# Axial attention with its row passes first and its local convolution moved to sixteen small TensorE tiles

### Which function is being tuned?

```python
v = group_norm(x)                       # 32 groups
q = v @ Wq.T + bq
k = (v @ Wk.T + bk) * 32 ** -0.5
v = v @ Wv.T + bv
lepe = depthwise_conv_5x5(v, Wlepe) + blepe          # 25 taps, one weight per channel and tap
# 8 heads of 32 channels
attn_w = softmax(einsum('bhqnd,bhknd->bhnqk', qr, kr) + mask_w)   # along each row
v1     = einsum('bhnqk,bhknd->bhqnd', attn_w, vr)
attn_h = softmax(einsum('bqwnd,bkwnd->bwnqk', qr, kr) + mask_h)   # along each column
out    = einsum('bwnqk,bkwnd->bqwnd', attn_h, v1)
x = x + (out + lepe) @ Wo.T + bo
```

### What does the change do?

Passes now run block 0 rows, block 1 rows, block 0 columns, block 1 columns. The turned values have two buffers, and the next pass's values are turned in eight groups between the items of a pass; a row pass writes its result over V. The copies of Q and K move to fixed items, and `QT` holds the turned Q of block 0. The products have two pairs of PSUM banks instead of one, the scores two banks instead of three. VectorE copies the turned probabilities out of PSUM, but for every second item of the column passes, which ScalarE keeps.

The local taps leave VectorE and the axial stage. All 25 become matmuls of 32 x 32 diagonal tiles, sixteen positions of the array in turn (four channel groups by four pixel chunks), in four sets within the linear stage. A set sums in four PSUM banks; ScalarE and VectorE add the bias into a stage, and sixteen DMAs bring the pieces to their place in the image.

```diff
-TAPS_ON_TENSOR = (CENTRE, 2, 7, 17, 22, CENTRE - 1, CENTRE + 1)
-LOCAL_BESIDE_LINEAR = 5
+TAP_ORDER = (CENTRE,) + tuple(t for t in range(LT) if t != CENTRE)
+CHUNKS_AT_ONCE = P // HD
+SETS = CB * NCH // CHUNKS_AT_ONCE
+SET_AFTER = (19, 27, 35, 42)
...
+        self.eye = n.sb("eye_folded", [P, HD])
+        self.diag = n.sb("w_diagonal", [P, CB, LT, HD])
+        self.stage = n.sb("local_aside", [P, HPB, CH])
+        self.ps = n.ps("ps_local", [P, HPB, CH])
...
+    def diagonals(self, dve):
         for b in range(CB):
-            for i, t in enumerate(TAPS_ON_TENSOR):
-                pool.tensor_scalar(self.diag[:, b, i, :], ident[:, :], self.w[:, b, t:t + 1], None,
-                                   ALU.mult).then_inc(self.diag_ready, 1)
-    def chunk_on_tensor(self, pe, b, c):
-        k = b * NCH + c
+            dve.tensor_tensor(self.diag[:, b, :, :], self.eye[:, :].unsqueeze(1).to_broadcast([P, LT, HD]),
+                              self.w[:, b, :].unsqueeze(2).to_broadcast([P, LT, HD]), ALU.mult).then_inc(self.diag_ready, 1)
...
+    def taps(self, pe, k):
+        b, h = divmod(k, SETS // CB)
         if k == 0:
-            pe.wait_ge(self.diag_ready, CB * len(TAPS_ON_TENSOR))
+            pe.wait_ge(self.diag_ready, CB)
         else:
-            pe.wait_ge(self.begun, k)
-        for i, t in enumerate(TAPS_ON_TENSOR):
-            dy, dx, y0, y1, x0, x1 = tap_area(c, t)
-            mm = pe.matmul(padded(self.ps[:, :], SIDE)[:, y0 - c * ROWS:y1 - c * ROWS, x0:x1], self.diag[:, b, i, :],
-                           padded(self.V_[:, b, :], SIDE)[:, y0 + dy:y1 + dy, x0 + dx:x1 + dx],
-                           start=i == 0, stop=i == len(TAPS_ON_TENSOR) - 1)
+            pe.wait_ge(self.taken_act, HPB // 2 * k)
+            pe.wait_ge(self.taken_dve, HPB // 2 * k)
+        for t in TAP_ORDER:
+            for r in range(HPB):
+                rows = slice(r * HD, (r + 1) * HD)
+                for j in range(CHUNKS_AT_ONCE):
+                    c = h * CHUNKS_AT_ONCE + j
+                    dy, dx, y0, y1, x0, x1 = tap_area(c, t)
+                    mm = pe.matmul(padded(self.ps[j * HD:(j + 1) * HD, r, :], SIDE)[:, y0 - c * ROWS:y1 - c * ROWS, x0:x1],
+                                   self.diag[rows, b, t, :],
+                                   padded(self.V_[rows, b, :], SIDE)[:, y0 + dy:y1 + dy, x0 + dx:x1 + dx],
+                                   start=t == TAP_ORDER[0], stop=t == TAP_ORDER[-1], tile_position=(r * HD, j * HD))
...
+    def take_act(self, act, k):
+        act.wait_ge(self.summed, k + 1)
+        if k:
+            act.wait_ge(self.placed, 16 * HPB * CHUNKS_AT_ONCE * k)
+        for r in range(HPB // 2):
+            act.activation(self.stage[:, r, :], self.ps[:, r, :], ACT.Identity,
+                           bias=self.bias[:, k // (SETS // CB), r:r + 1]).then_inc(self.taken_act, 1)
...
+    def place(self, sp, k):
+        b, h = divmod(k, SETS // CB)
+        sp.wait_ge(self.taken_act, HPB // 2 * (k + 1))
+        sp.wait_ge(self.taken_dve, HPB // 2 * (k + 1))
+        for r in range(HPB):
+            for j in range(CHUNKS_AT_ONCE):
+                c = h * CHUNKS_AT_ONCE + j
+                sp.dma_start(self.L[r * HD:(r + 1) * HD, b, c * CH:(c + 1) * CH],
+                             self.stage[j * HD:(j + 1) * HD, r, :]).then_inc(self.placed, 16)
...
+                for k in range(SETS):
+                    local.place(sp, k)
+                sp.wait_ge(local.placed, 16 * HPB * CHUNKS_AT_ONCE * SETS)
...
+                for i, (c, m, ob) in enumerate(work):
+                    if i not in by_act:
+                        if i in SET_AFTER:
+                            local.take_act(act, SET_AFTER.index(i))
+                        continue
...
-                    if m == 1 and ob == CB - 1:
-                        if c == 0:
-                            wait_moved(pe, CB * (NCH - 1))
-                        local.chunk_on_tensor(pe, 0, c)
+                    if i in SET_AFTER:
+                        k = SET_AFTER.index(i)
+                        if k == 0:
+                            for ob in range(CB):
+                                wait_moved(pe, CB * (NCH - 1) + ob)
...
-                    if m == 1 and c >= 2:
-                        if c == 2 and ob == 0:
-                            wait_moved(dve, CB * (NCH - 1))
-                        local.steps(dve, 0, LOCAL_BESIDE_LINEAR)
-def axial_attention(nc, ident, mask, x3_dram, Q, K, V_, L, local, ahead):
...
-        turned_v = n.sb("turned_v", [P, TILES, P])
-        v1 = n.sb("v1", [P, PX])
+        turned_v = n.sb("turned_v", [P, 2, TILES, P])
         e = n.sb("e", [P, R, CH])
         s = n.sb("s", [P, R, CH])
         pt = n.sb("prob_turned", [P, 2, CH])
         mx = n.sb("max", [P, R, 8])
         sm = n.sb("sum", [P, R, 8])
-        SS = 3
+        SS = 2
         ps_s = n.ps("ps_s", [P, SS, CH])
         ps_t = n.ps("ps_t", [P, 2, CH])
-        ps_v = n.ps("ps_v", [P, 2, CH])
+        ps_v = n.ps("ps_v", [P, 2, 2, CH])
...
-        passes = [(b, d) for b in range(CB) for d in range(2)]
-        items = [(p, u, j) for p in range(len(passes)) for u in range(UNITS) for j in range(HPB)]
+        passes = [(b, d) for d in range(2) for b in range(CB)]
+        NP = len(passes)
+        items = [(p, u, j) for p in range(NP) for u in range(UNITS) for j in range(HPB)]
         NI = UNITS * HPB
-        queries = (Q[:, 0, :], L[:, 1, :], Q[:, 1, :], K[:, 0, :])
-        keys = (K[:, 0, :], Q[:, 0, :], K[:, 1, :], Q[:, 0, :])
-        needs_permuted = (0, 1, UNITS, 2 * UNITS + 1)
+        N = len(items)
+        GROUPS = TILES // 4
+        GROUP_AT = (3, 5, 6, 8, 9, 11, 12, 14)
+        PERMUTE_AT = tuple(NI + k for k in (1, 2, 4, 7, 8, 10, 11, 13)) + tuple(2 * NI + k for k in (1, 2, 4, 7))
+        COPIES = ((Q[:, 0, :], K[:, 0, :]), (K[:, 0, :], Q[:, 1, :]), (Q[:, 1, :], K[:, 1, :]))
+        queries = (Q[:, 0, :], Q[:, 1, :], QT[:, :], K[:, 0, :])
+        keys = (K[:, 0, :], K[:, 1, :], Q[:, 0, :], Q[:, 1, :])
+        copies_needed = (0, 0, 1, 3)
+        use_of_v, use_of_item, by = {}, {}, []
+        for g in range(GROUPS):
+            use_of_v[0, g] = len(by)
+            by.append("act" if g % 2 == 0 else "dve")
+        for i in range(N):
+            p = i // NI
+            if p + 1 < NP and i % NI in GROUP_AT:
+                use_of_v[p + 1, GROUP_AT.index(i % NI)] = len(by)
+                by.append("act" if p + 1 == NP - 1 else "dve")
+            use_of_item[i] = len(by)
+            by.append("act" if passes[p][1] == 1 and i % 2 == 1 else "dve")
...
-                    if p == 1:
-                        pe.wait_ge(permuted, u + 1)
-                    elif p == 3 and u == 0 and j == 0:
-                        pe.wait_ge(permuted, 3 * UNITS)
+                    if u == 0 and j == 0 and copies_needed[p]:
+                        pe.wait_ge(permuted, UNITS * copies_needed[p])
...
+                def turn_v(p, g):
                     b, d = passes[p]
-                    src = V_[:, b, :] if d == 0 else v1[:, :]
-                    if d == 1:
+                    use = use_of_v[p, g]
+                    if d == 1 and g == 0:
                         pe.wait_ge(line, 2 * UNITS * (b + 1))
-                    for g in range(TILES // 4):
-                        k = p * (TILES // 4) + g
-                        pe.wait_ge(moved, p * NI) if g == 0 and p else None
-                        if g >= 2:
-                            pe.wait_ge(v_moved, k - 1)
-                        for t in range(4):
-                            mm = pe.transpose(ps_t[:, g % 2, t * P:(t + 1) * P],
-                                              src[:, (4 * g + t) * P:(4 * g + t + 1) * P], ident[:, :])
-                        mm.then_inc(v_turned, 1)
-                    pe.wait_ge(v_moved, (p + 1) * (TILES // 4))
+                    if use >= 2:
+                        wait_moved(pe, use - 2)
+                    for t in range(4):
+                        mm = pe.transpose(ps_t[:, use % 2, t * P:(t + 1) * P],
+                                          V_[:, b, (4 * g + t) * P:(4 * g + t + 1) * P], ident[:, :])
+                    mm.then_inc(turned, 1)
...
+                    unit = p * UNITS + u
+                    wait_moved(pe, use_of_item[i])
+                    if u == 0 and j == 0:
+                        for g in range(GROUPS - 2, GROUPS):
+                            wait_moved(pe, use_of_v[p, g])
+                    if j == 0 and unit >= 2:
+                        pe.wait_ge(line, 2 * min(unit - 1, CB * UNITS))
+                        if unit - 1 > CB * UNITS:
+                            pe.wait_ge(added, 2 * (unit - 1 - CB * UNITS))
...
+                for g in range(GROUPS):
+                    turn_v(0, g)
+                for i in range(N):
+                    if i + AHEAD < N:
+                        scores(i + AHEAD)
+                    if group_at(i):
```

(213 more changed lines are left out.)

85 lines of the change are left out of this document (31 added, 54 removed).

### What does the profiler show before the change?

How to read it: one execution, slowest core, us unless ns; L and a number is a source line. 1 busy time by engine, 2 the same in 40 slices (tenths; PEclk the granted TensorE clock), 3 DMA queues, 4 the chain that set the end, 5 groups by cost and what they waited for, 6 DMA issues and landing times. The chain is left out here.

```text
span 2792.4 us, 58552 instructions
## 1 busy us (share of the span) xinstructions
PE 2507.9 (90%) x23290; PEld 1396.3 (50%) x23290; DVE 2211.9 (79%) x2739; ACT 1664.0 (60%) x2583; POOL 284.0 (10%) x319
## 2 busy tenths in 40 slices
PE   6999999499999999999999968659898989879878
PEld 2444444255545555555566635224443734666665
DVE  7999999588888988889888761389999526875885
ACT  3011111299999999999999800345554331886652
POOL 0000000000000000000000000177776210000000
PEclk9999999699999999999999979859999999779867
DMA  5142320510110101010101030599999420000003
GB/s 186 51 147 95 136 88 30 140 63 13 37 35 14 45 7 42 7 42 7 45 4 45 9 127 1 139 403 409 402 405 380 158 80 1 6 2 2 2 2 121
DMA packets 89946, 274.12 MB, mean 98 GB/s; under 512 B 11648, under 2 KB 35472, under 8 KB 85536
## 3 DMA queue, kind: packets, MB, share of 16 engines
q0 software_dynamic: 41760, 151.55, 13.8%
q1 hardware_dynamic: 34440, 97.91, 11.6%
q10 hardware_dynamic: 13504, 21.11, 2.2%
HBM read 232.10 MB, written 38.42 MB: 97 GB/s over the span
## 5 line engine op out<-in xcount | busy, mean ns | idle before, releaser
L988 ACT ACTIVATE att_exp<-att_scores,att_affine_now 128x1368 f32<-128x1368 f32 x771 | 1034.9, 1401 | 13.2 <-PE att_scores L919 12.4
L919 PE MATMUL att_scores<-att_q_stack,att_k_stack 128*32 128x456 f16 x9276 | 820.7, 359 | 26.9 <-DMA att_k_stack<-unit_parts 17.9
L953 PE MATMUL att_pv<-att_exp,att_v_stack 128*32 128x456 f32 x4608 | 773.9, 548 | 0.4 <-issue 0.4
L1050 DVE TENSOR_TENSOR att_exp_sum<-att_exp_sum,att_exp 128x1368 f32<-128x1368 f32 x384 | 607.9, 1583 | 20.0 <-ACT att_exp L988 2.4
L919 PEld LDWEIGHTS att_scores<-att_q_stack,att_k_stack 128*32 128x32 f16 x9276 | 347.1, 96 | 398.0 <-ACT att_exp L988 206.5
L933 PE MATMUL att_pv<-att_exp_sum,att_pick 128*32 128x456 f32 x1158 | 539.6, 548 | 0.0
L402 PE MATMUL conv_pm<-conv_points,conv_w_points 128*128 128x504 f32 (+2 forms) x928 | 396.4, 587 | 0.7 <-ACT conv_stage L492 0.7
L1046 DVE TENSOR_TENSOR att_exp_sum<-att_exp 128x1368 f32<-128x1368 f32 x192 | 303.9, 1583 | 113.5 <-ACT att_exp L988 113.4
L1654 POOL DMA_INDIRECT dcn_gathered<-corner_table,corners_index x288 | 270.4, 939 | 161.4 <-issue 64.7
L402 PEld LDWEIGHTS conv_pm<-conv_points,conv_w_points 128*128 128x128 f32 x928 | 174.7, 190 | 222.4 <-issue 220.8
L1709 DVE SCALAR_TENSOR_TENSOR dcn_ps_v<-dcn_gathered,corners_weight,dcn_ps_v 128x256 f32<-128x256 f32 x576 | 238.4, 481 | 33.9 <-ACT dcn_ps_v L1666 33.9
(11 more groups left out here) (247 smaller groups left out, 2621.6 us busy)
## 6 DMA issues: line engine op xcount, KB each, us to landing
conv_w_even<-in_w_v SPq DMA_DIRECT2D x12, 960.0 KB, 5.3
att_q_stack<-unit_parts SPq DMA_DIRECT2D x36, 256.0 KB, 6.1
att_k_stack<-unit_parts SPq DMA_DIRECT2D x36, 256.0 KB, 7.0
unit_parts<-conv_stage ACTq DMA_DIRECT2D x8, 1024.0 KB, 4.0
corner_table<-off_x_turned SPq DMA_DIRECT2D x32, 256.0 KB, 4.0
conv_w_odd<-in_w_v SPq DMA_DIRECT2D x12, 640.0 KB, 6.5
conv_w_even<-in_w_k SPq DMA_DIRECT2D x12, 384.0 KB, 3.2
att_v_stack<-v_turned SPq DMA_DIRECT2D x9, 512.0 KB, 10.6
```

The lines of the kernel that those rows point to most:

```text
L919: mm = pe.matmul(sc[k:k + HD, mt % 2, c, 0:QC], ks[:, s, mt * P + k:mt * P + k + HD], qs[:, s, BEGIN[nb] + c * QC:BEGIN[nb] + (c + 1) * QC ...
L953: mm = pe.matmul(pv[c * HD:(c + 1) * HD, slot, 0:QC], vs[s][:, mt, :], e[:, mt % R, c, :], start=mt == 0, stop=mt == MT - 1)
L988: act.activation(e[:, mt % R, :, :], sc[:, mt % 2, :, 0:QC], ACT.Exp, scale=rate, bias=cur[:, slot, 1:2]).then_inc(exped, 1)
L1050: dve.tensor_tensor(t, t, e[:, at + k, :, :], ALU.add).then_inc(added, 1)
```

### How long did it take before?

| what | value |
|---|---|
| profiled execution: its own time / its span | 2794.21 us / 2792.4 us |
| busy over the span: TensorE, VectorE, ScalarE | 90%, 79%, 60% |
| stretch 2290 to 2340 (linear): PE, DVE, ACT busy of 50 us; granted clock | 50.00, 23.66, 10.55; 1.00 |
| stretch 2420 to 2460 (block 0 rows): PE, DVE, ACT of 40 us; clock | 32.48, 31.68, 34.99; 0.74 |
| stretch 2540 to 2580 (block 1 rows, with its taps on TensorE): PE, DVE, ACT of 40 us; clock | 37.91, 19.25, 20.31; 1.00 |
| stretch 2700 to 2740 (block 1 columns): PE, DVE, ACT of 40 us; clock | 34.76, 37.15, 26.10; 0.59 |
| first and last matmul of the values | 2394.3 and 2753.9 us |

### What happened to the run time?

Faster: a run takes 2.2% less time than it did.

The changed kernel took 2732.65 us (median of 4 runs, 2731.29 to 2734.91) against 2793.01 us before (median of 4 runs): ratio 0.978, 95% interval 0.977 to 0.980, so 60 us faster. The prediction was 2750 us, 2700 to 2800.

What follows compares the result with a forecast made beforehand. TensorE was taken to bound the linear stage, and an item pace of 4.1 us, with TensorE possibly the limit near 4.5, the axial stage. Sum: 2793 + 57 - 100 = 2750 us, range 2700 to 2800.

Steps and rivals of the forecast that it cites:

- The price of the linear stage: Linear stage: 3,200 tap records at 33 ns, about 105 us on TensorE, lengthen it by about 57 us; evictions and placing hide.
- The reason given for 33 ns: Linear-stage taps: the scores' 36 ns a record is about as fast as small tiles can be issued; 33 ns taken.
- The rival: Linear-stage taps: only eight tiles overlap, 53 ns a record, 170 us of taps, kernel about 2824 us; slower given 0.13.
- The step: Axial stage: 4.1 us per item for 64 items and 15 us at the start, 277 us, 100 us less.
- near 4.5 us at its low clock: Axial stage: TensorE may again be the limit, near 4.5 us per item, since scores slow where its clock is low.
- the listed gains: Axial stage loses TensorE's second half of taps, VectorE's tap work, idle turning boundaries and PSUM-pair waits; together 100 us less.

### Why was the prediction right, and where its sum was off?

The time was forecast as 2750 us, 43 us less; it fell by 60, to 2732.65 us. The mechanism was right on both sides: TensorE pays for the taps in the linear stage, and the axial stage gives back more. In the sum one term was right through two misses that cancel, and the other was too small.

**Main cause.** The local taps leave the axial stage, which shortens it by 75 us, and its rebuilt passes shorten it by another 44; the linear stage pays 58 us for the taps. From VectorE's first mask to the last product the axial stage went from 376.8 to 257.9 us. With the new taps and the old passes it was 301.5 us, and the kernel 2780.78 us: moving the taps is almost a wash by itself, 14 us or so, and most of the measured gain, 48 us by the medians, is the rebuild on top of it. The rebuild was not run without the move, so the split holds for this order of the two. Of the rebuild, turning the next pass's values between the items is the large piece: with the values turned in a block again the axial stage took 20.1 us more and the kernel 2754.02 us.

**The price of the linear stage came out right, partly by luck.** It was set at 57 us: the taps at 33 ns a record, and nothing for bringing their results to their place, which was to hide behind the last products. The first mask came 57.8 us later. The taps took 102.0 us, 31.9 ns a record, where this stage had spent 48.5 us on taps: 53.5 us more, 3.5 less than the price. And the placing did not hide. The sixteen DMAs of the last set are issued one after another over 10.01 us, the last lands at 2432.4 us, and the next stage begins behind them; TensorE's last products end at 2428.2 us, and its first scores wait 4.66 us, where before the change they had waited 1.03 (after, all engines, 2416 to 2436 us; then before, TensorE, 2350 to 2400 us):

```profile
2419.34 8.85 PE L1966 MATMUL lin_ps<-lin_xn,lin_w 128*128 128x512 f32 x20
...
2420.95 10.01 SPq L1877 DMA_DIRECT2D image_x<-lin_local_aside  x16
...
2432.85 3.27 PE L2093 MATMUL axial_ps_s<-axial_in_k,axial_in_q 32*64 32x64 f32 x64 [4.66 <-PEq L1914]
```

```profile
2375.87 1.91 PE L2049 MATMUL axial_ps_s<-axial_in_k,axial_in_q 32*64 32x64 f32 x64 [1.03 <-PEq L1893]
```

These 3.6 us stood in the sum as nothing.

**The reason given for 33 ns is not borne out.** It was that records come about as fast as they can be issued, after the scores' 36 ns. With half the columns in every record the taps took 87.2 us instead of 102.0, 27.3 ns a record, and inside bursts of 128 records 21 ns. So records can be issued faster than every 32 ns. Halving the columns took 11 ns off a record inside a burst; by these two lengths about 22 of the 32 ns go with the columns, an estimate. What makes 31.9 ns of the 26.5 that a perfect overlap would give stays open.

A record of the full array took 424 ns before the change, so a record of one of sixteen tiles costs 13.3 times less. The Trainium skill, on the page "TensorE: Matmul & The Clock Gate", section "Measured speedup vs the span model", gives a speedup of 10.6 for sixteen tiles; by that figure a record would cost 40 ns and the sets 128 us, an estimate. The trace has 13.3 and 102.0 us, and it decides.

**The rival failed where it began.** It had eight tiles overlap at most, 53 ns a record, and the kernel at 2824 us; 31.9 ns a record excludes that.

**The axial stage was under-valued, 100 us forecast and 119 measured.** The step was the pace of its items: 4.1 us each and 15 us at the start, 277 us. In the trace the 63 steps from the first mask to the last average 3.95 us, the slow first items among them, which is why no separate 15 us are due. The forecast feared that TensorE would hold the items near 4.5 us at its low clock. Where the clock is low it does: three scores of the changed kernel stand 4.80 us apart (start, length; TensorE), and the first two take 1.97 us each.

```profile
2651.93 1.97 PE L2093 MATMUL axial_ps_s<-axial_in_q,axial_in_k 32*64 32x64 f32 x32
...
2656.73 1.97 PE L2093 MATMUL axial_ps_s<-axial_in_q,axial_in_k 32*64 32x64 f32 x32
...
2661.53 1.18 PE L2093 MATMUL axial_ps_s<-axial_in_q,axial_in_k 32*64 32x64 f32 x32
```

But it is low less often. The two levels are 1.2 and 2.4 GHz, so a mean of 0.86 over 257.9 us means about 72 us at the lower one (2 x 0.14 x 257.9), against 196 us of 376.8 at 0.74 before and 169 us of 301.5 at 0.72 with the taps alone moved. With the taps alone moved items follow at 3.1 us at full clock (masks at 2451.04, 2454.18 and 2457.30 us) and at 4.8 where it is low (2473.45, 2478.25 and 2483.05). With fewer stops of TensorE at the boundaries more items run at the fast pace: with the values turned in a block again the clock was 0.82, about 100 us of 278.0 at the lower level. With all copies of the turned probabilities back on ScalarE it was 0.87, so those copies alone did not hold it down. That the higher clock is a part of the rebuild's 44 us, and not only its companion, is argued from these paces; no run changed the clock alone.

**One of the listed gains was not one.** The waits of the values for their PSUM pair were named among what the axial stage loses. With a single pair again, and all else as changed, the axial stage took 259.5 us instead of 257.9. The same holds for the copies that went from ScalarE to VectorE: putting them back added 20.7 us to ScalarE's busy time and 2.6 us to the stage. When both came back along with the blockwise turning the stage took 33.4 us more, 9 us beyond the sum of the three; but the copies of the turned values had then gone to ScalarE too, so the 9 us may be theirs.

### What carries over to other kernels?

When a change moves work from one stage to another and rebuilds the second, price both halves by themselves: here the move alone took 75 us from one stage and put 60 on the other, and the rebuild gave the rest. In a pipeline of in-order engines look at the boundaries first, where one block of preparation stands in front of the next item's first step: gaps of 16 us between two masks were visible before the change, and closing them was the largest single piece of the rebuild. The end of a stage deserves the same look: what is placed last has little left to hide behind, here 3.6 us. A resource taken off a busy engine or doubled need not show alone; undo several together before calling it worthless, and let that run undo nothing that no single run has priced.

### What did the runs show of the hardware that was not expected?

- Sixteen 32 x 32 tiles ran at 31.9 ns per record of about 512 columns; with half the columns the average was still 27.3 ns, but in bursts of 128 records at 21 ns (2.73 us), most of them 0.7 to 1.3 us apart, with no wait that the profile shows. Each of these bursts began 1.25 to 1.53 us after the `instruction` queue had landed a block of 16,384 bytes: the loading of code is the likely limit for matmuls this short, but no run changed it.
- The same axial program took 257.9 us at a mean granted clock of 0.86 and 272.5 us at 0.80, when only the stage before it was shorter by 15 us. It is one run; in it the whole gain of the stage before was given back, and what moved the clock is open.
- ScalarE could take 20.7 us more work in a stage in which it was already busy 224.5 of 257.9 us, for 2.6 us of the stage.
